# A graph network's edge stage: the near group's two-tile one-hots move from VectorE to GpSimd

## The chip, the cores and the metric

The kernel runs on one core of one Trainium2 chip. The metric is the device time of one execution in microseconds. Three runs took 5079.18, 5083.39 and 5089.1 us; the median is 5083.39 us.

## The reference, cut to what matters

Four graph layers with a residual and a layer norm each, over 6250 nodes of 128 features and 200,000 edges. The change lies in the fourth layer, which weighs every edge by an attention score:

```python
xc = x[row]                                   # features at an edge's source
xn = x[col]                                   # features at its destination
h = relu(xc @ W1[:d] + xn @ W1[d:] + b1)
mask = sigmoid(h @ W2 + b2)[:, 0]             # one weight for an edge
seg_sum = segment_sum(mask, row, n)
w = mask / (seg_sum[row] + 1e-09)
agg = segment_sum(w[:, None] * xn, row, n)    # weighted sum over a node's edges
out_emb = where(deg > 0, 0.5 * x + 0.5 * agg, x)
```

The two products with W1 are made once for each node before the edge stage (`u` for sources, `v` for destinations), so that an edge only needs `u[row] + v[col]`, the product with W2 along the features, and `xn`.

## The kernel before, in words

Edges are sorted into columns of 128; all edges of a column have their sources in one tile of 128 nodes. The function `edge_attention` takes the columns in steps of 12: three groups (`KINDS`) of `G` = 4 columns. Two groups are "far" (`FAR`, 0 and 1): the destinations of an edge can be any nodes, and GpSimd gathers their rows of 256 numbers (`v` and `x` side by side) from a table in HBM, one indirect DMA for a column, eight in a step (L1671). The third group is "near" (`NEARBY`, 2): all destinations of a column lie in two neighbouring tiles, whose `v` and `x` are kept in SBUF (`m.vx`), and TensorE looks them up by a matmul with a one-hot matrix.

The work is written out by hand, one queue of instructions for each engine, with semaphores between them. A plan in HBM tells each step's tiles and columns; the number of steps is read at run time. Steps 0 and 1 are written out, the others are a loop with two steps in its body, for the two homes `h` of the buffers.

What each engine does in a step, in its order:

- SyncE fetches the next step's lists, each spread over all partitions: three of low source rows (`lo`, L1685) and one of near destinations (`rel`, L1686), once VectorE has used the same home's last lists; and then a row of the plan (`steps`, L1678).
- GpSimd waits until VectorE has staged the row numbers of a far group (L1726) and issues its four gathers; it then does the same for the other far group. These gathers are for the step after the one that VectorE is in.
- VectorE loads the step's numbers into registers (L1641), stages the next step's row numbers (L1726), makes the next step's one-hots by edge (`hot`, L1733), and then goes through the three groups: it adds lookup and gathered row (far groups, L1767), scores four columns (L1777), makes the next step's one-hots by node (`hot_t`, L1737), and adds the weighted sums of the step before to their tiles (L1751). In the near group it also makes `hot_d` (L1740): for each of the two tiles one instruction over 128 x 512 that compares `rel` with the partition's number in that tile.
- TensorE goes through the groups too: lookups (far groups L1826, near group L1820 to L1822, where `hot_d` is the stationary side of L1820 and L1822), and behind each the weighted sums of the step before (L1837).
- ScalarE copies the near group's looked-up `x` out of PSUM (L1863), once the near lookups and the near sums of the step before are done, makes the weights (L1865), and scales the one-hots with them (L1871).

The semaphores that matter here: `s_rows` (row numbers staged), `s_u` (lookups of a group done), `s_agg` (sums of a group done), `s_hot_t` (one-hots by node done, in the near group `hot_d` included), `s_low` (lists landed). `hot_d` has one home: its next writer comes after the scores of the near group, so after its readers.

Of the kernel before, what the change touches and what calls it, by code (L numbers as in the profile page):

```python
# [4 lines left out]
F32 = mybir.dt.float32  # L5
# [4 lines left out]
ALU = mybir.AluOpType  # L10
# [3 lines left out]
P = 128  # L14
# [19 lines left out]
NEAR = GROUPS // 3  # L34
# [1559 lines left out]
def edge_attention(nc, m):  # L1594
# [6 lines left out]
    G = 4  # L1601
    FAR, NEARBY, KINDS = (0, 1), 2, (0, 1, 2)
    AW = D + 1
    ROW = 2 * D
    with ExitStack() as ctx:
        sb = lambda n, s, d: ctx.enter_context(nc.sbuf_tensor("ea_" + n, s, d))
        sem = lambda n: nc.alloc_semaphore("ea_" + n)
# [4 lines left out]
        spare = m.x_last[:, :, :].rearrange("p t d -> p (t d)")  # L1612
        GOT, NEAR = 4 * G * (ROW + 4), G * (D + 4)
        got = spare[:, 0:GOT].rearrange("p (h g k w) -> p h g k w", h=2, g=2, k=G)
        lo = sb("low_rows", [P, 2, 3, G * P], F16)
        rel = sb("near_rows", [P, 2, G * P], F16)
        hot = sb("onehot", [P, 2, 3, P, G], F16)
        hot_t = sb("onehot_t", [P, 3, G, P], F32)
        hot_d = spare[:, GOT + NEAR:GOT + NEAR + 2 * G * P].rearrange("p (a k e) -> p a k e", a=2, k=G)
        tail = lambda t: t[:, SCP:SCP + 3 * G * D].rearrange("p (g k d) -> p g k d", g=3, k=G)  # L1620
        hot_m = tail(m.slot_dst)
        near_x = spare[:, GOT:GOT + NEAR].rearrange("p (k w) -> p k w", k=G)
# [4 lines left out]
        psv = ctx.enter_context(nc.psum_tensor("ea_psv", [P, G, 2, D], F32))  # L1627
# [3 lines left out]
            sem(n) for n in ("v", "ones", "rows", "near_x", "add", "seen", "seen_sp", "seen_dve", "seen_pe", "read", "read_pe"))  # L1631
        s_hot_t, s_u, s_z, s_dot, s_mask, s_hot, s_hot_m, s_agg = (
            [sem(f"{n}{g}") for g in KINDS] for n in ("hot_t", "u", "z", "dot", "mask", "hot", "hot_m", "agg"))
        s_steps, s_low = ([sem(f"{n}{h}") for h in (0, 1)] for n in ("steps", "low"))
        s_got = [[sem(f"got{h}{g}") for g in FAR] for h in (0, 1)]
        block = ctx.enter_context(nc.Block())
# [25 lines left out]
        @block.gpsimd  # L1662
        def _(gp):
            def step(t, h, i, seen):
                for g in FAR:
                    gp.wait_ge(s_rows, t * 2 + (g + 1))
                    if seen >= 2:
                        gp.wait_ge(s_agg[g], t - 1)
                    gp.sem_inc(s_seen, 1)
                    for k in range(G):  # L1670
                        nc.gpsimd.indirect_dma_start(got[:, h, g, k, 0:ROW], None, m.table, bass.IndirectOffsetOnAxis(ap=row_s[:, h, g, k:k + 1], axis=0)).then_inc(s_got[h][g], 16)  # L1671
            nc.gpsimd.iota(ramp[:, :, :], pattern=[[1, P], [0, G]], base=0, channel_multiplier=0, allow_small_or_imprecise_dtypes=True).then_inc(s_ones, 1)
            turns(gp, step)

        @block.sync
        def _(sp):
            def fetch_steps(row, slot):
                sp.dma_start(steps[0:1, slot, :], m.plan[bass.ds(row, 1), :]).then_inc(s_steps[slot], 16)  # L1678

            def fetch_rows(slot, h):  # L1680

                base = load(sp, slot, 28, 4)
                for g in KINDS:
                    c = nc.s_assert_within(base[g], 0, SC, skip_runtime_bounds_check_because="the plan holds columns")
                    sp.dma_start(lo[:, h, g, :], m.low_rows[bass.ds(c, G), :].rearrange("(o a) b -> o (a b)", o=1).broadcast_to([P, G * P])).then_inc(s_low[h], 16)  # L1685
                sp.dma_start(rel[:, h, :], m.near_rows[bass.ds(c, G), :].rearrange("(o a) b -> o (a b)", o=1).broadcast_to([P, G * P])).then_inc(s_low[h], 16)  # L1686

            def step(t, h, i, seen):

                sp.wait_ge(s_steps[1 - h], i * 16 + (16 + 16 * h))  # L1690
                sp.sem_inc(s_seen_sp, 1)
                if seen >= 1:
                    for g in KINDS:
                        sp.wait_ge(s_hot_t[g], t)
                sp.sem_inc(s_seen_sp, 1)
                fetch_rows(1 - h, 1 - h)
                sp.wait_ge(s_read, t + 1)
                sp.sem_inc(s_seen_sp, 1)
                if seen >= 1:
                    sp.wait_ge(s_read_pe, t)  # L1700
                sp.sem_inc(s_seen_sp, 1)
                fetch_steps(t + 2, h)
            fetch_steps(0, 0)
            fetch_steps(1, 1)
            sp.wait_ge(s_steps[0], 16)
            fetch_rows(0, 0)
            turns(sp, step)

        @block.vector
        def _(dve):  # L1710
# [24 lines left out]
            def transposed(g, h, t=None):  # L1735
                flat = lambda x: x.rearrange("p k e -> p (k e)")
                ins = nc.vector.tensor_scalar(flat(hot_t[:, g, :, :]), lo[:, h, g, :], m.row_ids[:, 0:1], None, ALU.is_equal)  # L1737
                if g == NEARBY:
                    for a in (0, 1):
                        ins = nc.vector.tensor_scalar(flat(hot_d[:, a, :, :]), rel[:, h, :], m.row_ids[:, a:a + 1], None, ALU.is_equal)  # L1740
                ins.then_inc(s_hot_t[g], 1)

            def add(t, g, k, tile, home, seen):
# [62 lines left out]

        @block.tensor
        def _(pe):
            def lookups(t, g, tiles, first, seen):
                pe.wait_ge(s_hot_t[g], t + 1)  # L1810
                if seen >= 1:
                    pe.wait_ge((s_dot if g == NEARBY else s_z)[g], t)
                of = lambda table, v: table[:, bass.ds(v, 1), :].rearrange("p o w -> p (o w)")
                if g == NEARBY:
                    if seen >= 1:
                        pe.wait_ge(s_near_x, t)
                    for k in range(G):
                        near = [tile_at(first[k], NT - 2) + a for a in (0, 1)]
                        pair = lambda a: m.vx[:, bass.ds(near[a], 1), :, :].rearrange("p o c d -> p (o c d)")
                        nc.tensor.matmul(psv[:, k, :, :].rearrange("p c d -> p (c d)"), hot_d[:, 0, k, :], pair(0), start=True, stop=False)  # L1820
                        nc.tensor.matmul(psv[:, k, 0, :], hot_t[:, g, k, :], of(m.u, tile_at(tiles[k])), start=False, stop=False)  # L1821
                        ins = nc.tensor.matmul(psv[:, k, :, :].rearrange("p c d -> p (c d)"), hot_d[:, 1, k, :], pair(1), start=False, stop=True)  # L1822
                    ins.then_inc(s_u[g], 1)
                else:
                    for k in range(G):
                        ins = nc.tensor.matmul(psz[:, g, k, :], hot_t[:, g, k, :], of(m.u, tile_at(tiles[k])), start=True, stop=True)  # L1826
                    ins.then_inc(s_u[g], 1)
# [12 lines left out]
            def step(t, h, i, seen):  # L1840
                pe.wait_ge(s_steps[1 - h], i * 16 + (16 + 16 * h))
                pe.sem_inc(s_seen_pe, 1)
                v = load(pe, 1 - h, 0, 16)
                pe.sem_inc(s_read_pe, 1)
                for g in KINDS:
                    lookups(t, g, v[4 * g:4 * g + 4], v[12:16], seen)
                    if seen >= 1:
                        sums(t, g, 1 - h, (h + 1 + g) % 2, seen)

# [199 lines left out]
```

## Time and profile before

| | |
|---|---|
| median of three runs | 5083.39 us |
| the profiled execution, its own time | 5091.01 us |
| its span, first to last instruction | 5089.3 us |
| mean granted TensorE clock, share of full | 0.824 |
| TensorE busy (matmul) | 3860.5 us, 76% |
| VectorE busy | 3191.5 us, 63% |
| ScalarE busy | 2161.4 us, 42% |
| GpSimd busy | 1506.1 us, 30% |

The busy times are sums over all stages. The edge stage takes the last part of the span: its gathers and the instructions named above stand between some 2776 and 5002 us. There is 1.7 us of the profiled execution's time outside the span. In the rows below "idle" is the time in which an engine did nothing just before an instruction, and the arrow tells what ended most of it; "remote" stands where a semaphore was raised and no instruction of the profile had ended just before. "issue" is idle time in which the engine waited for nothing that the profile shows. Register, branch and semaphore instructions run on an engine's sequencer and are not counted as busy (DVEq is VectorE's).

### The profile page before, as it was taken

What the parts mean: (1) busy time and instruction counts of PE and PEld (TensorE: products, weight loads), DVE (VectorE), ACT (ScalarE), POOL (GpSimd) and SP (SyncE); (2) the same over time, 40 slices, a digit from 0 to 9 for tenths busy, and PEclk for the clock granted to TensorE, in tenths of its full rate; (3) what the DMA queues carried; (4) which work ended last, traced back from release to release, by engine and by line L of the source; (5) the groups of instructions that cost most, each with busy time, mean ns of one, the idle gap of its engine ahead of it and who ended that gap; (6) DMA issues with size and microseconds to landing.
All of it is one profiled execution on the core that took longest, in us unless ns stands there. A gap on an engine that the chain in (4) does not pass through costs nothing. (4 is left out here: it accounts for less than half of the span.)

```text
span 5089.3 us, 95769 instructions
## 1 busy us (share of the span) xinstructions
PE 3860.5 (76%) x20539; PEld 2661.8 (52%) x20540; DVE 3191.5 (63%) x13026; ACT 2161.4 (42%) x6722; POOL 1506.1 (30%) x1354
## 2 busy tenths in 40 slices
PE   5677755998999996896996767767777776777774
PEld 2276643333334443344445666666666666666663
DVE  8988877997888887003005555655655565565555
ACT  0087862666778886002004333333333333333334
POOL 0077741000000000002012445445444444544440
PEclk8755556999999998998998888788888788878876
DMA  0011120011122221884873333333333333333332
GB/s 27 1 7 7 7 51 15 36 51 66 73 88 95 95 101 54 301 304 160 304 246 101 95 94 98 95 92 99 95 95 95 97 95 92 99 95 94 96 95 42
DMA packets 223319, 490.20 MB, mean 96 GB/s; under 512 B 51737, under 2 KB 139696, under 8 KB 222880
## 3 DMA queue, kind: packets, MB, share of 16 engines
q1 hardware_dynamic: 156757, 342.16, 20.1%
q0 software_dynamic: 66336, 145.89, 10.8%
q14 instruction: 189, 1.55, 0.1%
q8 instruction: 37, 0.61, 0.1%
HBM read 388.91 MB, written 99.00 MB: 96 GB/s over the span
## 5 line engine op out<-in xcount | busy, mean ns | idle before, releaser
L1671 POOL DMA_INDIRECT xs<-edge_table,ea_row_stage x1088 | 1080.2, 993 | 1160.7 <-DVE ea_row_stage L1726 850.1
L1751 DVE TENSOR_TENSOR agg_t<-agg_t,ea_psa 128x129 f32 x1632 | 461.7, 283 | 862.9 <-remote 858.2
L1837 PE MATMUL ea_psa<-xs,slot_dst 128*128 128x129 f32 x3264 | 574.5, 331 | 421.7 <-DVE agg_t L1751 412.4
L1837 PEld LDWEIGHTS ea_psa<-xs,slot_dst 128*128 128x128 f32 x3264 | 519.8, 238 | 453.0 <-DVE agg_t L1751 441.0
L1226 PE MATMUL a_agg_ps<-a_adj_ring,parts 128*128 128x512 f16 (+1 forms) x2548 | 523.6, 369 | 47.4 <-DMA a_adj_ring<-adjacency 47.4
L1871 ACT ACTIVATE slot_dst<-ea_onehot,ea_mask 128x128 f32<-128x128 f16 x1632 | 534.8, 399 | 13.2
L1025 PE MATMUL ab_agg_ps<-ab_adj_stage,parts 128*128 128x512 f16 x1911 | 530.3, 388 | 0.0
L1826 PE MATMUL ea_psz<-parts,ea_onehot_t 128*128 x2176 | 341.8, 282 | 238.0 <-issue 218.0
L1865 ACT ACTIVATE ea_mask<-ea_dot,b 128x4 f32<-128x4 f32 x408 | 121.3, 297 | 833.2 <-issue 441.6
L450 ACT ACTIVATE dst_step<-iota,dst_low_bias 128x128 f16<-128x128 f16 x1188 | 357.6, 395 | 217.8 <-PEq L470 214.4
L1826 PEld LDWEIGHTS ea_psz<-parts,ea_onehot_t 128*128 128x128 f32 x2176 | 291.1, 194 | 279.3 <-issue 278.5
L1820 PE MATMUL ea_psv<-vx,xs 128*128 x1088 | 420.3, 476 | 2.7 <-DVE xs L1740 2.7
L1226 PEld LDWEIGHTS a_agg_ps<-a_adj_ring,parts 128*128 128x128 f16 x2548 | 242.1, 98 | 329.0 <-DMA a_adj_ring<-adjacency 48.2
L1098 ACT ACTIVATE ab_src_off<-iota,ab_neg_src 128x128 f16<-128x128 f16 x712 | 282.2, 396 | 301.6 <-PE ab_adj_ps L1046 139.7
L993 DVE TENSOR_SCALAR ab_dst_hot_middle<-iota,slot_dst 128x512 f16<-128x512 f16 x1218 | 392.1, 346 | 0.0
L1822 PE MATMUL ea_psv<-vx,xs 128*128 x1088 | 382.9, 439 | 0.0
L1132 ACT ACTIVATE ab_adj_stage<-ab_adj_ps 128x512 f16<-128x512 f32 x637 | 371.5, 604 | 17.4 <-PE ab_adj_ps L1051 15.5
L1366 POOL TENSOR_TENSOR parts<-xs,parts 128x896 f16<-128x896 f32 x7 | 13.2, 1881 | 1225.7 <-ACT parts L1360 1225.7
L1863 ACT ACTIVATE xs<-ea_psv 128x512 f32<-128x512 f32 x136 | 81.2, 597 | 650.4 <-remote 647.3
L1046 PE MATMUL ab_adj_ps<-ab_dst_hot_middle,ab_src_hot_middle 128*128 128x512 f16 x1218 | 338.0, 384 | 15.8 <-DVE ab_dst_hot_middle L993 5.9
L1025 PEld LDWEIGHTS ab_agg_ps<-ab_adj_stage,parts 128*128 128x128 bf16 x1911 | 190.4, 100 | 228.8 <-issue 19.4
L1821 PEld LDWEIGHTS ea_psv<-parts,ea_onehot_t 128*128 128x128 f32 x1088 | 263.5, 242 | 53.9
(379 smaller groups left out, 6869.0 us busy)
## 6 DMA issues: line engine op xcount, KB each, us to landing
a_adj_ring<-adjacency SPq DMA_DIRECT2D x182, 896.0 KB, 4.6
ea_low_rows<-low_rows SPq DMA_DIRECT2D x411, 128.0 KB
adjacency<-ab_adj_stage SPq DMA_DIRECT2D x91, 512.0 KB, 2.6
adjacency<-ab_adj_stage SPq DMA_DIRECT2D x91, 384.0 KB, 2.3
ea_near_rows<-near_rows SPq DMA_DIRECT2D x137, 128.0 KB
xs<-edge_table,ea_row_stage POOLq DMA_INDIRECT x1088
edge_table<-vx SPq DMA_DIRECT2D x12, 512.0 KB, 2.9
out<-vx SPq DMA_DIRECT2D x6, 448.0 KB
```

The lines of the kernel that those rows point to most:

```text
L450: ins = nc.scalar.activation(step[:, h, k, :], m.iota128h[:, :], ACT.Sign, bias=m.lo_bias[:, bass.ds(n * K + k, 1)])
L993: return nc.vector.tensor_scalar(dst[:, k, :], m.iota512[:, :], float(t * SPAN), m.slot_dst[:, bass.ds(c, 1)], ALU.add, ALU.is_equal)
L1025: ins = nc.tensor.matmul(agg_ps[:, :], lhs(r, t), stage[:, k, :], start=start and r == 0, stop=stop and r == parts - 1)
L1132: nc.scalar.activation(stage[:, k, :], ps[:, k, :], ACT.Copy, accum_out=col(m.out_deg, n * TG + k)).then_inc(s_taken[k], 1)
L1226: ins = nc.tensor.matmul(ps[:, h, 0:width], lhs(r, t), ring[:, g % SLOTS, k * DB:k * DB + width], start=t == 0 and r == 0, stop=t == NT - ...
L1671: nc.gpsimd.indirect_dma_start(got[:, h, g, k, 0:ROW], None, m.table, bass.IndirectOffsetOnAxis(ap=row_s[:, h, g, k:k + 1], axis=0)).then_ ...
L1751: ins = nc.vector.tensor_tensor(dst, dst, psa[:, home, k, 0:AW], ALU.add)
L1820: nc.tensor.matmul(psv[:, k, :, :].rearrange("p c d -> p (c d)"), hot_d[:, 0, k, :], pair(0), start=True, stop=False)
L1822: ins = nc.tensor.matmul(psv[:, k, :, :].rearrange("p c d -> p (c d)"), hot_d[:, 1, k, :], pair(1), start=False, stop=True)
L1826: ins = nc.tensor.matmul(psz[:, g, k, :], hot_t[:, g, k, :], of(m.u, tile_at(tiles[k])), start=True, stop=True)
L1837: ins = nc.tensor.matmul(psa[:, home, k, 0:AW], hot_m[:, g, k, :], what, start=True, stop=True)
L1871: ins = nc.scalar.activation(hot_m[:, g, k, :], hot[:, h, g, :, k], ACT.Copy, scale=mask[:, g, k:k + 1])
```

## The change

`hot_d` is made by GpSimd, in eight blocks of 128 x 128 a step: block (tile `g`, column `k`) directly behind the gather of far group `g`, column `k`. It gets two homes, in the third part of `m.parts`, which this stage doesn't use otherwise. Ahead of the first block of a step GpSimd waits for the step's lists and for the near lookups of two steps before. SyncE, before it fetches new lists, also waits for GpSimd's blocks; TensorE, before the near lookups, too. VectorE's two instructions over 128 x 512 go.

```diff
-        hot_d = spare[:, GOT + NEAR:GOT + NEAR + 2 * G * P].rearrange("p (a k e) -> p a k e", a=2, k=G)
+        third = m.parts[:, 2, :, :].rearrange("p t d -> p (t d)").bitcast(F32)
+        hot_d = third[:, 0:4 * G * P].rearrange("p (h a k e) -> p h a k e", h=2, a=2, k=G)
...
+        s_hot_d = sem("hot_d")
...
                     for k in range(G):
                         nc.gpsimd.indirect_dma_start(got[:, h, g, k, 0:ROW], None, m.table, bass.IndirectOffsetOnAxis(ap=row_s[:, h, g, k:k + 1], axis=0)).then_inc(s_got[h][g], 16)
+                        if g == k == 0:
+                            gp.wait_ge(s_low[h], i * 64 + 64)
+                            if seen >= 2:
+                                gp.wait_ge(s_u[NEARBY], t - 1)
+                            gp.sem_inc(s_seen, 1)
+                        ins = nc.gpsimd.tensor_scalar(hot_d[:, h, g, k, :], rel[:, h, k * P:(k + 1) * P], m.row_ids[:, g:g + 1], None, ALU.is_equal)
+                ins.then_inc(s_hot_d, 1)
...
                     for g in KINDS:
                         sp.wait_ge(s_hot_t[g], t)
+                    sp.wait_ge(s_hot_d, t)
...
                 ins = nc.vector.tensor_scalar(flat(hot_t[:, g, :, :]), lo[:, h, g, :], m.row_ids[:, 0:1], None, ALU.is_equal)
-                if g == NEARBY:
-                    for a in (0, 1):
-                        ins = nc.vector.tensor_scalar(flat(hot_d[:, a, :, :]), rel[:, h, :], m.row_ids[:, a:a + 1], None, ALU.is_equal)
                 ins.then_inc(s_hot_t[g], 1)
...
+                    pe.wait_ge(s_hot_d, t + 1)
                     for k in range(G):
...
-                        nc.tensor.matmul(psv[:, k, :, :].rearrange("p c d -> p (c d)"), hot_d[:, 0, k, :], pair(0), start=True, stop=False)
+                        nc.tensor.matmul(psv[:, k, :, :].rearrange("p c d -> p (c d)"), hot_d[:, h, 0, k, :], pair(0), start=True, stop=False)
```

## Rows read from the trace of the kernel before

**Rows 1.** The page's costliest groups: name, count | busy us, mean ns | idle before, releaser.
```profile
L1671 POOL DMA_INDIRECT xs<-edge_table,ea_row_stage x1088 | 1080.2, 993 | 1160.7 <-DVE ea_row_stage L1726 850.1
```
**Rows 2.** Waits from 2800 to 5000: who <- for whom: us, times, longest.
```profile
DVE agg_t L1751 <- remote: 850.9, 133, 7.7
POOL xs L1671 <- DVE ea_row_stage L1726: 831.8, 132, 6.6
```
**Rows 3.** Timeline of GpSimd, one step: start, duration, name, count [idle before it].
```profile
4012.41 0.94 POOL L1671 DMA_INDIRECT xs<-edge_table,ea_row_stage  x1 [6.52 <-DVE ea_row_stage L1726]
...
4014.99 1.16 POOL L1671 DMA_INDIRECT xs<-edge_table,ea_row_stage  x1 [0.30 <-issue]
4016.46 0.95 POOL L1671 DMA_INDIRECT xs<-edge_table,ea_row_stage  x1 [0.30 <-issue]
...
4021.63 0.95 POOL L1671 DMA_INDIRECT xs<-edge_table,ea_row_stage  x1 [0.30 <-issue]
4028.66 1.14 POOL L1671 DMA_INDIRECT xs<-edge_table,ea_row_stage  x1 [6.08 <-DVE ea_row_stage L1726]
```
**Rows 4.** Timelines of TensorE and ScalarE in the same step.
```profile
4018.25 0.60 PE L1822 MATMUL ea_psv<-vx,xs 128*128 x2
4018.68 1.05 PE L1837 MATMUL ea_psa<-xs,slot_dst 128*128 128x129 f32 x8
...
4024.23 0.60 ACT L1863 ACTIVATE xs<-ea_psv 128x512 f32<-128x512 f32 x1 [4.96 <-remote]
```
**Rows 5.** Timelines of GpSimd and ScalarE, last train and last step.
```profile
4978.68 0.95 POOL L1671 DMA_INDIRECT xs<-edge_table,ea_row_stage  x1 [0.30 <-issue]
...
4981.32 0.60 ACT L1863 ACTIVATE xs<-ea_psv 128x512 f32<-128x512 f32 x1 [4.37 <-remote]
...
4993.06 0.60 ACT L1863 ACTIVATE xs<-ea_psv 128x512 f32<-128x512 f32 x1 [0.58 <-PE ea_psa L1837]
```
**Rows 6.** Line L1863 from 2800 to 5000: count, ns min/median/max, first and last start.
```profile
L1863 ACT ACTIVATE xs<-ea_psv x134: 597/597/598, 2803.2 to 4993.1; 128x512 f32<-128x512 f32 x134
```
**Rows 7.** Timelines of ScalarE and GpSimd, a step whose train has a hole.
```profile
2967.44 0.60 ACT L1863 ACTIVATE xs<-ea_psv 128x512 f32<-128x512 f32 x1 [4.90 <-remote]
...
2974.86 0.94 POOL L1671 DMA_INDIRECT xs<-edge_table,ea_row_stage  x1 [1.85 <-issue]
...
2982.41 0.95 POOL L1671 DMA_INDIRECT xs<-edge_table,ea_row_stage  x1 [0.30 <-issue]
...
2984.97 0.60 ACT L1863 ACTIVATE xs<-ea_psv 128x512 f32<-128x512 f32 x1 [6.38 <-remote]
```
**Rows 8.** Timeline of VectorE from the near group's one-hots to the staged rows.
```profile
4026.51 0.87 DVE L1740 TENSOR_SCALAR xs<-ea_near_rows,row_ids 128x512 f32<-128x512 f16 x2
4027.30 0.28 DVE L1751 TENSOR_TENSOR agg_t<-agg_t,ea_psa 128x129 f32 x1
4027.63 0.29 DVE L1726 COPY ea_row_stage<-slot_dst 128x4 int32 x2
```
**Rows 9.** Line L1641 on VectorE's sequencer in the same stretch.
```profile
L1641 DVEq TENSOR_LOAD <-ea_steps x1: 1098/1098/1098, 4026.3 to 4026.3; - x1
```
**Rows 10.** Groups of GpSimd by form, and line L425 (ns min/median/max).
```profile
L112 POOL TENSOR_SCALAR_AFFINE_SELECT ident<-ones 128x128 f32<-128x128 f32 x1 | 0.3, 292 | 0.1
...
L1582 POOL TENSOR_TENSOR layer_y<-xs,b 128x128 f32<-128x128 f32 x1 | 0.5, 460 | 0.0
...
L425 POOL TENSOR_TENSOR record_rows<-both_parts x98: 307/685/6210, 249.5 to 700.2; 128x64 f32<-128x64 f32 x98
```
**Rows 11.** Timeline of GpSimd at the start of the program.
```profile
1.58 0.23 POOL L107 IOTA iota<- 128x128 f32 x1
1.77 0.13 POOL L108 IOTA row_id<- 128x1 f32 x1
```
**Rows 12.** SyncE's waits, 2800 to 5000; line L1671 there (ns min/median/max).
```profile
SPq L1694 <- DVE xs L1740: 1440.9, 132, 12.8
...
L1671 POOL DMA_INDIRECT xs<-edge_table,ea_row_stage x1058: 942/947/1172, 2799.5 to 4978.7; - x177
```

More of the change, by code:

```diff
@@ L1808, in _, with lookups @@
         def _(pe):
-            def lookups(t, g, tiles, first, seen):
+            def lookups(t, g, h, tiles, first, seen):
                 pe.wait_ge(s_hot_t[g], t + 1)
@@ L1819, in lookups @@
                         pair = lambda a: m.vx[:, bass.ds(near[a], 1), :, :].rearrange("p o c d -> p (o c d)")
-                        nc.tensor.matmul(psv[:, k, :, :].rearrange("p c d -> p (c d)"), hot_d[:, 0, k, :], pair(0), start=True, stop=False)
+                        nc.tensor.matmul(psv[:, k, :, :].rearrange("p c d -> p (c d)"), hot_d[:, h, 0, k, :], pair(0), start=True, stop=False)
                         nc.tensor.matmul(psv[:, k, 0, :], hot_t[:, g, k, :], of(m.u, tile_at(tiles[k])), start=False, stop=False)
-                        ins = nc.tensor.matmul(psv[:, k, :, :].rearrange("p c d -> p (c d)"), hot_d[:, 1, k, :], pair(1), start=False, stop=True)
+                        ins = nc.tensor.matmul(psv[:, k, :, :].rearrange("p c d -> p (c d)"), hot_d[:, h, 1, k, :], pair(1), start=False, stop=True)
                     ins.then_inc(s_u[g], 1)
@@ L1845, in step @@
                 for g in KINDS:
-                    lookups(t, g, v[4 * g:4 * g + 4], v[12:16], seen)
+                    lookups(t, g, h, v[4 * g:4 * g + 4], v[12:16], seen)
                     if seen >= 1:
```

## The prediction, made before the changed kernel was run

> **What bounds the kernel now.** The page's busy shares average stages with different limits, so I went first to its costliest groups. The dearest is the gather of the edge stage: 1088 on GpSimd, eight a step, so 136 steps [rows 1]. The same row gives 1160.7 us of idle time, mostly until VectorE stages row numbers (L1726). GpSimd is therefore no plain throughput limit: it works in a train of eight, then waits.
>
> The waits inside the stage show a ring [rows 2]. GpSimd waits 831.8 us for VectorE's L1726; VectorE waits 850.9 us before L1751, for something named "remote", so no instruction had just ended that could have released it.
>
> The timeline of one step tells what it is. The train starts at 4012.41, its gathers come every 1.25 us when undisturbed (0.95 and a gap of 0.30), and the last ends at 4022.58 [rows 3]. TensorE finishes the near lookups (L1822) at 4018.85 and the near sums (L1837) at 4019.73, which is all that L1863 waits for; yet L1863 starts only at 4024.23, after 4.96 us of idle time on ScalarE [rows 4], 1.65 us after the last gather's end. Two other places say that this is no accident. In the last step, when the last train had long ended at 4979.63, L1863 follows the near sums after an idle time of 0.58 us and that step takes 11.74 us, against 16.47 on average over the 133 intervals of L1863 [rows 5, 6]. And in a step where the train has a hole of 1.85 instead of 0.30 us, L1863 again starts 1.61 us after the last gather, and the step takes 17.53 us [rows 7]. So, as far as rows show it: while a train runs, what TensorE finishes for the near group is not seen, and **the length of the train goes into the step**.
>
> The ring in one step: L1863 at 4024.23, rows staged at 4027.63 (3.40), first gather at 4028.66 (1.03), a train of 10.2, then 1.65: 16.3 us.
>
> **The change, part by part.**
>
> *VectorE loses two one-hots of 128x512.* They are 0.79 us of a step, 4026.51 to 4027.30 [rows 8]. They do stand in the 3.40 us between L1863 and the staging of rows. But the staging waits for something else too: VectorE's load of the step's numbers from SBUF (L1641) runs on its sequencer from 4026.3 for 1.098 us, to 4027.4, and the copy L1726 starts at 4027.63, 0.23 us behind it [rows 8, 9]. The load started before the first of the two one-hots did, at 4026.51, with both still queued on the engine, so their removal should not bring it forward. One such load stands in every step. I take the gain on the ring as **0**; the bound on the other side is the whole 0.79 us, 136 x 0.79 = 107 us. L1751 behind the one-hots, and the sums on TensorE that wait for it, come up to 0.79 us earlier; the near lookups behind those end 5.4 us ahead of L1863 as it is [rows 4], so nothing comes of that.
>
> *GpSimd gains eight one-hots of 128x128 a step, one behind each gather.* Seven stand ahead of the last gather and lengthen the train; the eighth runs in the 1.65 us after it. The trace has no such operation on GpSimd. Bounds: below, nothing, if the block fits in the 0.30 us gap that follows each gather [rows 3]; above, the 685 ns median of a small two-input add (L425) that ran beside VectorE, though it took 307 ns at best and 6210 at worst [rows 10]. Between them lie a select by comparison of 128x128 at 292 ns and an add of 128x128 at 460 [rows 10]. The select is nearest: one tensor read, one comparison, f32 out. I take **0.292 us**, all of it in series, because the gap of 0.30 follows a gather's end even when that gather took 1.16 us [rows 3], so it looks like work that GpSimd must do after each gather, not like waiting for a clock. The sum: 7 x 0.292 = 2.04 us a step, x 136 = **278 us**.
>
> The Trainium skill (Perfetto Trace Analysis, "GPSIMD Engine Instruction") says that a GpSimd span should not be trusted, and the spacing of starts be used. Here an iota of 128x128 has a span of 0.23 us and the next instruction starts 0.19 us after it [rows 11], so the trace agrees; with that spacing the sum would be 7 x 0.19 x 136 = 181 us.
>
> *Waits added.* GpSimd waits, behind the first gather, for the fetched row lists and for the near lookups of two steps before. The lists of a step are issued by SyncE when VectorE is through with the same home's lists (L1740), and a whole step of 16 us lies between that and the train of the step that reads them. Queued behind this wait are the seven other gathers, so if it were late it would delay them all; I see nothing late, 0. SyncE's new wait, for GpSimd's blocks, asks for an earlier train than the one that runs; SyncE waits 1440.9 us on VectorE's L1740 already [rows 12], and will wait on L1737 instead, 0.79 us earlier; what it then issues, the next lists, three of low rows and one of near rows, starts that much sooner. TensorE's new wait asks for blocks that are made with the previous train, which ended before L1863, and the near lookups of the next step come after the copy L1726 that follows L1863 by 3.4 us. 0. The two homes lie in memory that the stage doesn't use otherwise.
>
> *Sum.* The profiled execution took 5091.0 us (span 5089.3). 5091.0 + 278 = 5369; that execution lies 7.6 over the median of the three runs, so against the median 5083.4 + 278 = **5361 us**.
>
> **The rivals.**
>
> *Hidden in the gap.* The 0.30 us are a pause of the queue, and the block fills it: 0 to 0.15 us each, 0 to 143 us, 5083 to 5226. For it: 0.292 fits in 0.30. Against: the gap keeps its length behind long gathers.
>
> *Blocked by VectorE.* The blocks read SBUF just when VectorE works through the two far groups, and they stretch as L425 did: 0.685 us gives 7 x 0.685 x 136 = 652 us, 5735. For it: gathers themselves range from 942 to 1172 ns [rows 12], the long ones beside L1737. Against: VectorE is idle through the later part of a train, its 850.9 us of waiting [rows 2]. The Trainium skill (SBUF — State Buffer, "Who interferes with whom") states that a VectorE operation with two inputs in SBUF and a GpSimd operation that reads SBUF shut each other out for the whole instruction, and L425's spread agrees.
>
> *The train lets TensorE through: faster.* Whatever hides TensorE's results during a train may need it to be dense. With 0.29 us of other work behind each gather they could come out in between. Then L1863 would no longer wait for the end, row numbers would be staged before the train is over, and GpSimd alone would set the pace: 8 x (1.25 + 0.29) = 12.3 us, above the 11.74 of the step without a train. 136 x (16.47 - 12.3) = 567, 4516 us; 4960 and less if it helps only in part. It decides as soon as the near sums are seen one gather early. For it: the step without a train. Against: the 0.30 us gaps, and even the hole of 1.85 us early in a train, didn't bring L1863 forward.
>
> *VectorE's time was on the ring after all.* Blocks hidden, load brought forward by 0.79: 107 us off, 4976.
>
> **How the numbers follow.** Forecast (block 0.15 to 0.60, 5226 to 5654): 0.50. Hidden: 0.16, of which 0.06 is within 10 us of now. Blocked, over 5654: 0.11. Train lets through: 0.15. VectorE's time: 0.08. Faster by over 0.2% (what a measurement of this kernel can just tell) is 0.15 + 0.08 = 0.23, the same 0.06, slower 0.10 + 0.50 + 0.11 = 0.71. From 4960 to 5700 lie the forecast, the hidden case, VectorE's time and a little of the other two, some 0.8; the forecast's own range is 5226 to 5654.
>
> **What would show it.** Right: starts of gathers 1.5 to 1.6 us apart, trains of 12.2 us, L1863 still about 1.65 us behind the last gather, the copy L1726 still 3.4 us behind L1863 with VectorE idle before it. Wrong on the price: gathers still 1.25 apart (hidden), or blocks of 0.6 us and more (blocked). Wrong on the mechanism: L1863 starting before the last gather, and GpSimd no longer waiting for L1726; or the copy closer than 3.4 us to L1863.

## The result, and the profile after

The kernel after took 4947.45 us (median of 8 runs, 4943.95 to 4952.05), the kernel before 5084.21 us on the same chip (8 runs, 5079.18 to 5092.27). The ratio is 0.973, 95% interval 0.972 to 0.9741: faster by 2.7%, where 5361 us had been forecast. It lies on the other side of no change, and just outside the range, whose lower end was 4960.

First the page's groups of the kernel after (name, count | busy us, mean ns | idle before, releaser):

```profile
L1673 POOL DMA_INDIRECT xs<-edge_table,ea_row_stage x1088 | 1142.6, 1050 | 196.4 <-issue 176.6
L1828 PE MATMUL ea_psv<-vx,parts 128*128 x1088 | 487.5, 543 | 545.0 <-POOL parts L1679 545.0
L1679 POOL TENSOR_SCALAR parts<-ea_near_rows,row_ids 128x128 f32<-128x128 f16 x1088 | 734.6, 675 | 37.3
```

The gather's row answers to [rows 1]. Its idle time fell from 1160.7 to 196.4 us, and what is left is nearly all "issue", 0.17 us per gather: GpSimd waits for others only in 19.8 of these 196.4 us. The new row, L1679, is the block; it takes 675 ns in the mean. TensorE now waits 545 us for these blocks.

The waits between 2800 and 4500 us (who <- for whom: us, times, longest):

```profile
PE ea_psv L1828 <- POOL parts L1679: 432.5, 110, 5.3
DVE agg_t L1758 <- PE ea_psa L1845: 378.7, 98, 4.8
ACT xs L1871 <- PE ea_psa L1845: 257.8, 98, 3.6
POOL xs L1673 <- issue: 142.7, 839, 0.2
POOL xs L1673 <- DVE ea_row_stage L1736: 7.1, 43, 0.2
```

The same waits of the kernel before, in the same stretch of time:

```profile
DVE agg_t L1751 <- remote: 660.1, 103, 7.7
POOL xs L1671 <- DVE ea_row_stage L1726: 649.6, 103, 6.6
```

"remote" is gone. What VectorE and ScalarE wait for is now TensorE's own instruction (L1845), which has just ended; and GpSimd's 649.6 us of waiting for row numbers have become 7.1, 0.17 a time.

One step, in the timelines of GpSimd, TensorE, ScalarE and VectorE (start, duration, engine, line, count [idle before it]):

```profile
4019.80 1.05 POOL L1673 DMA_INDIRECT xs<-edge_table,ea_row_stage  x1 [0.17 <-issue]
4020.89 0.63 POOL L1679 TENSOR_SCALAR parts<-ea_near_rows,row_ids 128x128 f32<-128x128 f16 x1
4021.68 1.03 POOL L1673 DMA_INDIRECT xs<-edge_table,ea_row_stage  x1 [0.17 <-issue]
4022.75 0.62 POOL L1679 TENSOR_SCALAR parts<-ea_near_rows,row_ids 128x128 f32<-128x128 f16 x1
4023.55 1.03 POOL L1673 DMA_INDIRECT xs<-edge_table,ea_row_stage  x1 [0.17 <-issue]
...
4022.51 1.05 PE L1845 MATMUL ea_psa<-xs,slot_dst 128*128 128x129 f32 x8
...
4007.03 0.60 ACT L1871 ACTIVATE xs<-ea_psv 128x512 f32<-128x512 f32 x1 [2.41 <-PE ea_psv L1830]
...
4023.67 0.60 ACT L1871 ACTIVATE xs<-ea_psv 128x512 f32<-128x512 f32 x1 [2.45 <-PE ea_psa L1845]
...
4010.43 0.34 DVE L1736 COPY ea_row_stage<-slot_dst 128x4 int32 x2 [0.78 <-issue]
```

Undisturbed gathers start 1.87 to 1.88 us apart. The near sums on TensorE end at 4023.56, L1871 starts at 4023.67, with a gather running. In the kernel before, the same copy waited from 4019.73 to 4024.23, 4.5 us, until the train was over [rows 4]. The copy that stages row numbers still comes 3.40 us behind L1871 (4007.03 to 4010.43), and VectorE stands idle for 0.78 us ahead of it.

The lines of L1871 and L1679 (count, ns min/median/max, first and last start):

```profile
L1871 ACT ACTIVATE xs<-ea_psv x136: 597/597/598, 2773.0 to 4856.9; 128x512 f32<-128x512 f32 x136
L1679 POOL TENSOR_SCALAR parts<-ea_near_rows,row_ids x1088: 624/629/1154, 2751.5 to 4848.9; 128x128 f32<-128x128 f16 x182
```

A step is (4856.9 - 2773.0) / 135 = 15.44 us, against 16.47 [rows 6]. Eight pairs on GpSimd, each a gather of 1.050 us in the mean, a block of 0.675 and gaps of 0.17 and 0.04, make 8 x 1.935 = 15.5: that is all of it, and GpSimd is the bound now.

### The profile page after: what moved, and what is told of

It reads as the page before. It is cut to its first block and busy times, and to the rows that moved or that the text cites. A ratio compares the mean times of both kernels' runs of the same rounds, so it can differ in the third digit from the quotient of the medians.

```text
span 4953.7 us, 96922 instructions
## 1 busy us (share of the span) xinstructions
PE 3806.5 (77%) x20539; PEld 2599.8 (52%) x20540; DVE 3171.7 (64%) x12752; ACT 2160.7 (44%) x6722; POOL 2302.2 (46%) x2442
## 3 DMA queue, kind: packets, MB, share of 16 engines
q0 software_dynamic: 66336, 145.89, 10.9%
q14 instruction: 189, 1.55, 0.1%
## 5 line engine op out<-in xcount | busy, mean ns | idle before, releaser
L1673 POOL DMA_INDIRECT xs<-edge_table,ea_row_stage x1088 | 1142.6, 1050 | 196.4 <-issue 176.6
L1828 PE MATMUL ea_psv<-vx,parts 128*128 x1088 | 487.5, 543 | 545.0 <-POOL parts L1679 545.0
L1679 POOL TENSOR_SCALAR parts<-ea_near_rows,row_ids 128x128 f32<-128x128 f16 x1088 | 734.6, 675 | 37.3
L1828 PEld LDWEIGHTS ea_psv<-vx,parts 128*128 128x128 f32 x1088 | 280.9, 273 | 618.5 <-issue 570.4
L1845 PE MATMUL ea_psa<-xs,slot_dst 128*128 128x129 f32 x3264 | 445.3, 279 | 18.6 <-DVE agg_t L1758 13.1
L1845 PEld LDWEIGHTS ea_psa<-xs,slot_dst 128*128 128x128 f32 x3264 | 407.1, 192 | 51.4 <-DVE agg_t L1758 41.2
L1830 PE MATMUL ea_psv<-vx,parts 128*128 x1088 | 422.7, 479 | 0.0
L1132 ACT ACTIVATE ab_adj_stage<-ab_adj_ps 128x512 f16<-128x512 f32 x637 | 372.0, 605 | 17.3 <-PE ab_adj_ps L1051 15.5
L1784 DVE SCALAR_TENSOR_TENSOR slot_src<-slot_src,w 128x128 f32<-128x128 f32 x1088 | 325.0, 317 | 0.1
L1829 PEld LDWEIGHTS ea_psv<-parts,ea_onehot_t 128*128 128x128 f32 x1088 | 288.4, 265 | 66.3
L425 POOL TENSOR_TENSOR record_rows<-both_parts 128x64 f32<-128x64 f32 x98 | 182.8, 1866 | 294.4 <-ACT both_parts L456 294.4
```

Source lines behind the costliest of these rows:

```text
L1132: nc.scalar.activation(stage[:, k, :], ps[:, k, :], ACT.Copy, accum_out=col(m.out_deg, n * TG + k)).then_inc(s_taken[k], 1)
L1679: ins = nc.gpsimd.tensor_scalar(hot_d[:, h, g, k, :], rel[:, h, k * P:(k + 1) * P], m.row_ids[:, g:g + 1], None, ALU.is_equal)
L1845: ins = nc.tensor.matmul(psa[:, home, k, 0:AW], hot_m[:, g, k, :], what, start=True, stop=True)
```

## The experiments

What had to be told apart at first: is it what stands between the gathers that lets TensorE's results through (theory), or VectorE's relief or the new homes (rival)? "The hold" is the time between the end of TensorE's near sums and the moment at which VectorE and ScalarE go on. The step is read in each run from the line of the near copy (L1863 of before), first and last start over 135 intervals; the waits are those between 2800 and 4500 us throughout, where the kernel before has 660.1 us, 103 times, for VectorE's add "<- remote".

**A tiny memset behind every gather (e1).**

```diff
+                    if g == 0 and seen >= 2:
+                        gp.wait_ge(s_idle, t - 1)
+                        gp.sem_inc(s_seen, 1)
                     for k in range(G):
                         nc.gpsimd.indirect_dma_start(...)
+                        ins = nc.gpsimd.memset(idle[:, h, g * G + k:g * G + k + 1], 0.0)
+                ins.then_inc(s_idle, 1)
```

> The kernel before, with one GpSimd memset of 128x1 behind each of the eight gathers of a step; VectorE still makes the near group's one-hots, and nobody reads what the memset writes. Theory (the dense train): what holds back TensorE's results in the kernel before is a train of gathers with nothing of GpSimd's own between them, so any GpSimd operation between two gathers lets them through. It expects no near lookup, sum or far lookup that is seen 2.7 to 5 us late, and the step set either by GpSimd, 8 x (1.03 + 0.17 + about 0.1 to 0.3) = 10.4 to 12 us, or by the ring of VectorE, TensorE and ScalarE at about 12 to 13 us: 4340 to 4600 us in all. Rival (the new homes, or VectorE's relief, lift the hold): here neither is changed, so the step stays at 16.4 us or grows by 8 x 0.1: 5080 to 5200 us.

Measured: 5101.55 us, ratio 1.0034 (1.0022 to 1.0047). The hold stays, 16.60 us a step; so "any GpSimd operation" falls. GpSimd's timeline says why it tests less than meant:

```profile
4018.91 0.95 POOL L1676 DMA_INDIRECT xs<-edge_table,ea_row_stage  x1 [0.19 <-issue]
4019.86 0.11 POOL L1677 MEMSET ea_idle<- 128x1 f32 x1
4020.16 0.95 POOL L1676 DMA_INDIRECT xs<-edge_table,ea_row_stage  x1 [0.19 <-issue]
```

The memset's 0.11 us fits into the gap of 0.30, which shrinks to 0.19: the starts stay 1.25 us apart.

**The kernel after without its blocks (e2).**

```diff
                     for k in range(G):
                         nc.gpsimd.indirect_dma_start(...)
+                        if seen >= 2:
+                            continue
...
-                ins.then_inc(s_hot_d, 1)
+                if seen < 2:
+                    ins.then_inc(s_hot_d, 1)
```

with SyncE's and TensorE's waits for the blocks set to the constant 2.

> The kernel after, with GpSimd making the blocks in the first two steps only; these near one-hots then serve all steps, so the eight blocks of each later step are left out, while VectorE's relief and the two homes in the third part stay. The dense train expects the hold to come back, the step at 16.3 to 16.5 us, and 5060 to 5100 us (VectorE's relief being worth nothing). The rival (homes or VectorE's relief lift the hold) expects the step to be free and shorter than the one of after, since GpSimd has 8 x 0.65 us less: 10 to 12.5 us, 4300 to 4600 us.

Measured: 5071.51 us (one run; before 5084.21), 16.29 us a step. The waits of this kernel:

```profile
DVE agg_t L1759 <- remote: 639.1, 103, 6.7
POOL xs L1673 <- DVE ea_row_stage L1737: 627.9, 103, 6.6
```

The hold is back, 639.1 of 660.1 us, with VectorE relieved and both homes in place. The rival is out, and VectorE's 0.79 us a step are worth 5084.21 - 5071.51 = 12.7 us by this one run, 0.09 us a step. In this kernel too the copy follows the near copy by 3.39 us.

**One memset in a train (e3), and one signal of the queue behind each gather (e5).**

```diff
+                        if g * G + k == 3:
+                            ins = nc.gpsimd.memset(idle[:, h, 0:1], 0.0)
```

> The kernel before, with one memset of 128x1 in a step, behind the fourth gather alone, so that the train falls into two halves of four. If a break lets through all that is waiting, TensorE's near lookups are seen at the break, at the latest 4 x 1.2 = 5 us after the train began, and the step is shorter by some 3 to 4 us: 4500 to 4750 us. If the whole train must be loose, the second half still holds the sums and the step stays at 15 to 16.4 us: 4900 to 5080 us. The rival (homes or VectorE's relief) expects no change: 5080 us.

```diff
                         nc.gpsimd.indirect_dma_start(...)
+                        gp.sem_inc(s_seen, 1)
```

> The kernel before, with GpSimd's queue raising a semaphore behind each gather: an instruction of the sequencer between the gathers, none of the engine. If what lets TensorE's results through is an operation that the engine itself executes, nothing changes: 5070 to 5110 us, step 16.4 us. If the sequencer's turning to any other instruction is enough, the step falls as with the memset: 4340 to 4600 us. If only the cadence of the gathers counts, it moves by as much as the signals stretch the train, with 8 x 0.05 us hardly at all.

Measured: 5092.65 and 5097.58 us (one run each), both 16.49 us a step, hold unchanged (662.1 and 662.5 us). Like e1, neither changes the spacing, so both fit whatever counts the spacing.

What was left: the bytes of the gathers, their spacing, or a long operation of the engine. Four runs separate them.

**Gathers of an eighth of a row (e6).**

```diff
-got[:, h, g, k, 0:ROW], None, m.table, ...
+got[:, h, g, k, 0:ROW // 8], None, m.table.rearrange("n (a w) -> (n a) w", a=8), ...
```

The row numbers stay the same; each now picks a piece of 32 numbers of the table.

> The kernel before, whose gathers fetch an eighth of each row (32 of 256 numbers; the rest of the tile keeps what lay there, so the sums are of other data). Number and cadence of the gathers stay as they are, their bytes fall from 134 KB to 17 KB each. A break that is short (the 0.11 us memset) did not lift the hold, so either the gathers' bytes or the closeness of the gathers as such makes it. Theory of the bytes: TensorE's results come in time, the step falls to 10.5 to 12.5 us and the time to 4300 to 4550 us. Theory of the closeness (the work of issuing): the hold stays, the step is 16.0 to 16.5 us, the last data landing at most 0.5 us earlier: 5020 to 5090 us.

Measured: 5084.45 us (one run; before 5079.89), 16.48 us a step. The queue's row on the page (packets, MB, share of 16 engines) and the wait, with the queue's row of the kernel before first:

```profile
q0 software_dynamic: 66336, 145.89, 10.8%
...
q0 software_dynamic: 48928, 21.11, 3.5%
...
DVE agg_t L1751 <- remote: 657.9, 103, 7.7
```

21.11 MB in place of 145.89, fewer packets too, and the hold is as it was, 657.9 us against 660.1. The bytes are out.

**Sixteen signals behind each gather (e7).**

```diff
+                        for _ in range(16):
+                            gp.sem_inc(s_seen, 1)
```

> The kernel before, with sixteen instructions of GpSimd's sequencer (raises of a semaphore that nobody waits for) behind each gather: the gathers come further apart, and the engine itself does nothing in between. One such instruction did not change the spacing of 1.25 us; sixteen at an estimated 0.03 to 0.06 us each, of which about one gather's 0.95 us may run ahead, leave 1.25 to 1.9 us. Theory of the spacing: at 1.6 us or more the hold goes as in the kernel after, step 13 to 15.5 us, 4600 to 4950 us; at less than 1.4 us it stays (5084 to 5250 us). Theory of the long operation (only an operation that keeps the engine itself busy between gathers lifts the hold): the hold stays at any spacing, and the step grows by 8 times the extra spacing: 5084 plus 136 x 8 x the extra, up to 5750 us.

Measured: 4829.54 us (one run), 0.951 of the time before, 14.55 us a step; gathers start 1.71 us apart. No "remote" is left among the waits:

```profile
POOL xs L1671 <- issue: 778.0, 930, 3.3
DVE slot_src L1769 <- DMA xs<-edge_table,ea_row_stage: 369.2, 126, 4.2
```

VectorE now waits for the gathered data, so the gathers' pace sets the step. Nothing was given to GpSimd's engine, VectorE does all its old work, and the hold is gone: **it is the spacing of the gathers**, not what GpSimd's engine does in it.

**Half blocks, the other half on VectorE (e8).**

```diff
-ins = nc.gpsimd.tensor_scalar(hot_d[:, h, g, k, :], rel[:, h, k * P:(k + 1) * P], m.row_ids[:, g:g + 1], None, ALU.is_equal)
+n = (g * G + k) * P // 2
+ins = nc.gpsimd.tensor_scalar(hot_d[:, h, 0, :, :].rearrange("p k e -> p (k e)")[:, n:n + P // 2], rel[:, h, n:n + P // 2], m.row_ids[:, 0:1], None, ALU.is_equal)
...
+if g == NEARBY:
+    ins = nc.vector.tensor_scalar(flat(hot_d[:, h, 1, :, :]), rel[:, h, :], m.row_ids[:, 1:2], None, ALU.is_equal)
```

> The kernel after, with half of the work given back: GpSimd makes only the first tile's one-hot, in eight blocks of 128x64, and VectorE makes the second tile's in one instruction of 128x512. GpSimd's block should take about 0.35 us, so a pair of gather and block 1.5 to 1.6 us. If a spacing of 1.5 us is wide enough for TensorE's results, GpSimd still sets the pace and the step falls to 8 x 1.55 = 12.4 us, or to the ring without hold of about 13 us: 4500 to 4650 us, less than both kernels. If the hold begins somewhere between 1.25 and 1.9 us and is not over at 1.55, the train of 12.4 us goes into the step and it comes out at 17 to 18.5 us: 5200 to 5400 us.

Measured: 4792.99 us, ratio 0.9433 (0.9417 to 0.9449), 14.29 us a step. Free of the hold, but outside both times that were expected, as the block is dearer than the 0.35 us taken. The two lines of GpSimd:

```profile
L1673 POOL DMA_INDIRECT xs<-edge_table,ea_row_stage x1088: 1012/1031/1296, 2746.8 to 4687.5; - x182
L1680 POOL TENSOR_SCALAR parts<-ea_near_rows,row_ids x1088: 462/467/992, 2748.0 to 4688.6; 128x64 f32<-128x64 f16 x182
```

With 629 ns for 128 columns and 467 for 64, a block costs 2.5 ns a column and about 305 ns whatever its width. And a gather behind a block takes 1.03 us in the median, not the 0.947 of the gathers before [rows 12].

**A memset of 128x128 (e9).** As e1, into memory that the stage doesn't use otherwise, 128 columns wide.

> The kernel before, with one memset of 128x128 behind each gather, whose result nobody reads, into the homes that the blocks of after have. The memset should take 0.15 to 0.35 us, the pair 1.3 to 1.5 us. If the spacing decides and the limit lies below it, the step falls to 12 us and the time to 4400 to 4550 us; if the limit lies above, the hold stays and the step grows by 8 x 0.05 to 0.25 us: 5130 to 5360 us. Beside the half blocks it tells whether the kind of operation counts (reading operands against writing alone) or only the time that it takes.

Measured: 4831.66 us (one run), 14.61 us a step, starts 1.33 to 1.34 us apart where undisturbed. A case between the two that were expected:

```profile
DVE agg_t L1759 <- remote: 465.9, 104, 7.3
```

The hold is there in most steps and shorter, and the time lies 5% below that of before. So the hold doesn't go in one jump.

**Twelve, thirteen and fourteen signals (e10 to e12).** The edit of e7 with another number.

> The kernel before, with twelve raises of a semaphore that nobody waits for behind each gather. In the run with sixteen, one took 0.078 us of GpSimd's sequencer and gathers started every 1.71 us, so sixteen and a constant of 0.46 us; twelve should give 1.40 us. Theory of the spacing, with the limit below 1.40: no hold, GpSimd sets the pace, the step is 8 x 1.40 + 0.85 (what was over in the run with sixteen) = 12.05 us, against 14.53 there: 4830 - 136 x 2.5 = 4490 us. With a limit above 1.40: hold for all or part of the steps as with the 128x128 memset at 1.34 us (14.5 us a step, 4832 us) or as in the kernel before plus 8 x 0.15 us: 4830 to 5250 us.

> The same with thirteen raises: gathers every 1.47 us. Without hold the step is 8 x 1.47 + 0.85 = 12.6 us and the time 4830 - 136 x 1.9 = 4570 us; with the hold in all or part of the steps 4830 to 5300 us.

> The same with fourteen raises: gathers every 1.55 us. Without hold the step is 8 x 1.55 + 0.85 = 13.25 us and the time 4830 - 136 x 1.28 = 4655 us; with the hold in all or part of the steps 4830 to 5350 us. Across the three and the run with sixteen, the theory of the spacing expects one limit: above it the time falls in proportion as the spacing falls (87 us for each signal less), below it it jumps up. The theory of the long operation is out already, as sixteen signals lifted the hold with no operation of the engine's.

Measured, beside 5053.32 of the kernel before on that chip: 4752.57 (ratio 0.9401), 4781.37 (0.946) and 4723.37 us (0.9344, 0.9329 to 0.936); 14.03, 14.21 and 13.80 us a step. All three missed: no hold to speak of ("remote" stands at 6.3 us, 10 times with twelve signals, and not at all with more), but no step of 12 to 13.3 us either. GpSimd's timeline with fourteen:

```profile
4008.39 0.94 POOL L1671 DMA_INDIRECT xs<-edge_table,ea_row_stage  x1 [0.61 <-issue]
4010.60 0.94 POOL L1671 DMA_INDIRECT xs<-edge_table,ea_row_stage  x1 [1.27 <-issue]
4014.69 0.94 POOL L1671 DMA_INDIRECT xs<-edge_table,ea_row_stage  x1 [3.14 <-issue]
```

Between ordinary gaps of 0.61 stand pauses of 1.27 and 3.14 us in which GpSimd waits for nothing that the profile shows. A spacing made of queue instructions brings pauses of its own, so these runs can't be put on one scale with the memsets.

**Memsets of 256 and 384 columns, and one behind every second gather (e13 to e15).** As e9, with one home of memory and so a wait for the last memset of the step before, ahead of each step's first gather.

```diff
+                    if g == 0 and seen >= 1:
+                        gp.wait_ge(s_idle, t)
+                        gp.sem_inc(s_seen, 1)
```

> The kernel before, with one memset of 128x256 behind each gather, whose result nobody reads. The memsets of 128x1 and 128x128 took 0.11 and 0.22 us, so this one should take 0.33 us and gathers start every 0.95 + 0.33 + 0.17 = 1.45 us. If the hold is over at that spacing, the step is 8 x 1.45 + 0.85 = 12.45 us and the time 5084 - 136 x (16.47 - 12.45) = 4537 us. If it is still there in part, as at 1.34 us (14.54 us a step), the step stays at 14 to 15.5 us: 4750 to 4950 us.

> The same with 128x384: memset 0.44 us, gathers every 1.56 us. Without hold the step is 8 x 1.56 + 0.85 = 13.3 us and the time 5084 - 136 x 3.15 = 4656 us; with it in part 14 to 16 us a step, 4750 to 5020 us. If the 13.8 us that fourteen signals gave at 1.55 us came from the signals' own pauses in the queue (about 3 us in every second step), this run comes out lower than that one's 4723 us; if from something else in the ring, as high.

> The same memset of 128x384, but only behind every second gather, so that starts of gathers lie 1.25 and 1.56 us apart in turn, 1.40 in the mean. If the mean counts, it does as twelve signals at 1.40 would without their pauses: 8 x 1.40 + 0.85 = 12.1 us where the hold is over at 1.40 (4485 us), or 14 to 15 us where it is not (4750 to 4900 us). If the closest pair counts, the hold stays as at 1.25 us throughout: 16.5 to 17.7 us a step, 5090 to 5250 us.

Measured: 4699.14 (ratio 0.9257, 0.9241 to 0.9272), 4708.27 (0.9268, 0.9252 to 0.9283) and 4895.63 us (0.9644, 0.961 to 0.9678); steps of 13.55, 13.71 and 15.02 us. The waits, in order 256, 384, every second:

```profile
DVE agg_t L1759 <- remote: 257.2, 89, 5.3
POOL xs L1677 <- DVE ea_row_stage L1734: 148.7, 92, 3.1
```

```profile
POOL xs L1677 <- POOL parts L1678: 98.2, 125, 0.8
```

```profile
DVE agg_t L1760 <- remote: 489.1, 111, 6.3
```

At 1.45 us (256) the hold is there in part, and the time lies between the two that were expected. At 1.55 (384) it is gone, but GpSimd stands 0.79 us a step for the wait that the experiment itself added, and the time is 52 us above the 4656 expected. One memset in two gathers (1.25 and 1.55 in turn) acts neither as its closest pair, 660.1 us of hold at 1.25, nor as its mean of 1.40, which would lie between 465.9 at 1.34 and 257.2 at 1.45: with 489.1 us it stands between the two, although its step of 15.02 us is close to the 14 to 15 named for the mean.

**The same with that wait behind the first gather (e16, 384 columns; e17, 320).**

```diff
                         nc.gpsimd.indirect_dma_start(...)
+                        if g == k == 0 and seen >= 1:
+                            gp.wait_ge(s_idle, t)
+                            gp.sem_inc(s_seen, 1)
+                        ins = nc.gpsimd.memset(idle[:, g * G + k, :], 0.0)
+                ins.then_inc(s_idle, 1)
```

> The kernel before with the 128x384 memset behind every gather, the wait for the last memset of the step before standing behind the first gather instead of ahead of it. In the run with the wait ahead, GpSimd stood still 0.79 us for it in 132 of the steps seen; if GpSimd's pace sets the step, all of that comes back: 13.67 - 0.75 = 12.9 us, 4708 - 136 x 0.75 = 4606 us. If another part of the ring (VectorE, TensorE) sets it, the time stays at 4690 to 4710 us.

> The same with 128x320: memset 0.385 us, gathers every 1.50 us. If the hold is over at 1.50, the step is shorter by 8 x 0.055 = 0.44 us than with 384: 4545 us where that one gives 4606. If it is back in part, releases that the profile shows as remote appear again, and the time is above that of 384: 4610 to 4720 us.

Measured, beside 5059.17 of the kernel before: 4626.36 us, ratio 0.9144 (0.9132 to 0.9157), and **4579.97 us, ratio 0.9054 (0.9041 to 0.9066)**; 13.05 and 12.71 us a step. Of e14's wait, 0.66 of the 0.75 us expected come back. The narrower memset gains 46 us of the 61 expected, with a trace of the hold left. GpSimd's timeline with 320 columns, and its "remote":

```profile
4000.68 0.38 POOL L1678 MEMSET parts<- 128x320 f32 x1
4001.24 0.95 POOL L1674 DMA_INDIRECT xs<-edge_table,ea_row_stage  x1 [0.17 <-issue]
4002.18 0.39 POOL L1678 MEMSET parts<- 128x320 f32 x1
4002.73 0.95 POOL L1674 DMA_INDIRECT xs<-edge_table,ea_row_stage  x1 [0.16 <-issue]
...
DVE agg_t L1759 <- remote: 11.1, 6, 3.2
```

Gathers start 1.49 us apart where undisturbed, 11.1 us of hold are left of 660.1, and 8 x 1.49 = 11.9 us of the step's 12.71 are GpSimd's pairs. This kernel, the old one with eight memsets that nobody reads, beats both: ratio 0.9054, where the kernel after has 0.973.

Memsets and blocks on one scale (starts where undisturbed):

| between two gathers | starts, us | VectorE's add <- remote, us | step, us |
|---|---|---|---|
| nothing (before) | 1.25 | 660.1 | 16.47 |
| memset 128x1 | 1.25 | 669.7 | 16.60 |
| 384 columns, every second | 1.25 / 1.55 | 489.1 | 15.02 |
| memset, 128 columns | 1.34 | 465.9 | 14.61 |
| memset, 256 | 1.45 | 257.2 | 13.55 |
| memset, 320 (late wait) | 1.49 | 11.1 | 12.71 |
| memset, 384 (late wait) | 1.55 | 0 | 13.05 |
| half block | 1.70 | 0 | 14.29 |
| block (after) | 1.87 | 0 | 15.44 |

Below 1.49 us a step is paid for by the hold, above it by GpSimd's pace; the kernel after stands far above. The rows differ in more than the memset's width: the added wait stands ahead of the first gather with 256 columns and behind it with 320 and 384, so how much of the fall from 257.2 to 11.1 us the 0.04 us of spacing make was not separated.

## Why the prediction was wrong

**The step that failed: "the length of the train goes into the step".** It was read off a kernel in which every train has its gathers 1.25 us apart, and in that form it holds only there: at 1.34 us the hold is already shorter. The block was then added to the train as if the rule came with it: 278 us slower. The runs showed the opposite: spacing the gathers to 1.87 us takes the hold away, 660.1 us of waiting to none, and the step falls from 16.47 to 15.44 us. The rival "the train lets TensorE through" had the condition right (the train has to be dense) and got 0.15. What was set against it, the hole of 1.85 us in one train [rows 7], said less than it seemed to. The hole ends at 2974.86; the near sums of that step, in TensorE's timeline of the kernel before, come later, among gathers that are dense again:

```profile
2978.04 1.05 PE L1837 MATMUL ea_psa<-xs,slot_dst 128*128 128x129 f32 x8
```

The near group's lookups and sums ended only after the hole, so it had nothing of theirs to let through.

**The price of a block: 0.292 us taken, 0.629 in the median and 0.675 in the mean measured.** The select of 128x128 was the wrong neighbour; the upper bound from L425 (0.685) was the better one, though not for the reason that the rival gave, disturbance by VectorE: 0.624 is already the shortest of 1088 blocks. VectorE took 0.79 us for two one-hots of 512 columns [rows 8], 0.77 ns a column with all fixed cost in it; GpSimd's 2.5 ns a column are over three times that, and each block costs some 305 ns besides. The Trainium skill (GPSIMD Engine Reference, "Elementwise — side-by-side cycle accounting") gives about 2.6 cycles an element for GpSimd against 1 for VectorE, its 2.6 for an operation with two tensor inputs. A block has one, so these runs don't test that figure.

**The spacing: 1.25 + 0.29 = 1.54 taken, 1.87 measured.** Besides the block's price, two small terms moved in opposite directions: the gather itself went from 0.947 to 1.033 us in the median, and the gap ahead of it from 0.30 to 0.17. That the gap "looks like work that GpSimd must do after each gather" holds at most for the 0.17 us that stay: with every operation tried behind the gather the gap shrinks, and the 0.11 us memset vanished in it.

**The two failures together.** With the mechanism mended and the price left, the sum is the rival's, 8 x 1.54 = 12.3 us a step and 4516 us. Memsets at 1.49 and 1.55 us gave 12.71 and 13.05 us, some 0.7 over eight spacings: the rival left out the longer gathers and memsets among the eight and the turn from one train to the next. The steps as measured account for the result: (16.47 - 15.44) x 136 = 140 us off 5091.0 are 4951, and the profiled execution of after took 4955.7.

**What held.** VectorE's relief was costed at nothing because of its load (L1641), and the copy still follows the near copy by 3.40 us with VectorE idle for 0.78 ahead of it; e2, with the relief and the homes alone, is 12.7 us faster of the 107 that stood as the bound. GpSimd's new waits cost nothing: its idle time is "issue" but for 19.8 us in the whole stage. SyncE's and TensorE's new waits were wrongly seen: they were to find blocks made long before, and with trains that follow each other without a pause they end last instead, 545 us on TensorE and, on SyncE, in its row below (waits from 2800 to 4857 us), 1242 us. As GpSimd sets the pace, neither is what the step is made of.

```profile
SPq L1704 <- POOL parts L1679: 1242.0, 132, 10.4
```

The Trainium skill's rule on VectorE and GpSimd shutting each other out (SBUF — State Buffer, "Who interferes with whom") had a rival of its own, 0.685 us a block on that ground. The trace of after bears out a small part of it. In the timelines of GpSimd and VectorE a block beside the two-input one-hots of L1743 takes 1.01 us, where undisturbed ones take 0.63:

```profile
4010.82 1.01 POOL L1679 TENSOR_SCALAR parts<-ea_near_rows,row_ids 128x128 f32<-128x128 f16 x1
...
4010.68 1.19 DVE L1743 TENSOR_TENSOR ea_onehot<-ea_src_low,ea_ramp 128x512 f16<-128x512 f16 x3
```

Over all blocks such delays come to the distance of the mean from the median, 0.05 us each; how much of it this rule makes is not separated.

**What stays open.** How closely spaced gathers keep TensorE's results from being seen is not shown. It isn't the bytes (e6), nor what GpSimd's engine does in between (e7), nor VectorE's relief or the homes (e2). Nor is it TensorE's clock: the near sums take 1.05 us in the step with the hold [rows 4] as in the one without, above, and the mean granted clock from 2800 to 4500 us is 0.81 of 2.4 GHz before and 0.83 after. Gathers of fewer rows were not tried.

TensorE itself is held up, too. In the step of [rows 4] its next lookups (L1826) stop in the middle of a group of eight, with nothing to wait for, and go on just before L1863 is released at 4024.23. In the kernel before, the waits from 2800 to 4500 us and TensorE's timeline:

```profile
PE ea_psz L1826 <- issue: 168.0, 230, 1.9
...
4021.85 0.27 PE L1826 MATMUL ea_psz<-parts,ea_onehot_t 128*128 x1 [0.21 <-issue]
4022.55 0.37 PE L1826 MATMUL ea_psz<-parts,ea_onehot_t 128*128 x1 [0.44 <-issue]
4023.99 0.74 PE L1826 MATMUL ea_psz<-parts,ea_onehot_t 128*128 x5 [1.07 <-issue]
```

These pauses shrink with the hold: 18.5 us with the memset of 128 columns, 11.0 with 256, none in the kernel after. So whether news of finished results is late, or something stops TensorE along with it, is open as well.

With twelve signals the hold was nearly gone though neighbours stood down to 1.40 us apart, and with 256 columns, at 1.45, it was there in part. So the spacing of neighbours isn't the whole measure; the pauses of 0.9 us and more in the signals' trains may be the rest, which no run here separates.

## What to carry to other kernels

A rule read from one operating point ("the train's length goes into the step") holds for that point: before adding work to a stage, ask which rate the stall behind it depends on, and try the cheapest change of that rate. Where results of one engine are seen late by a time that ends with a train on another engine, "remote" with no instruction that just ended, try early on what it costs to space that train out: here eight useless memsets of 0.38 us gave 9.5%, over three times what the useful blocks did. And where the trace has no row for an operation on an engine, the dearer neighbour deserves as much weight as the one with the likeliest name.

## What the runs showed of the hardware

- While gathers on GpSimd start 1.25 us apart, what TensorE has finished is seen late; VectorE waits for it up to 7.7 us at a time, and TensorE's own next lookups pause (168.0 us). The hold shrinks with the spacing (660, 466, 257, 11 us of waiting at 1.25, 1.34, 1.45, 1.49) and is gone at 1.55. Cutting the gathers' bytes to an eighth (e6) changed nothing.
- GpSimd makes a one-hot (f16 in, f32 out) in 0.467 us for 64 columns and 0.629 for 128; a memset takes 0.113 us for one column, 0.218 for 128, 0.326 for 256, 0.433 for 384.
- A memset of 0.11 us behind a gather leaves the starts 1.25 us apart: it goes into the gap of 0.30, of which 0.19 stay (e1, 0.3% slower in all); behind wider memsets and blocks 0.17 stay.
- A single signal on GpSimd's queue behind each gather leaves the spacing as it is (e5, one run of 5097.58 us against 5084.21); with fourteen there are pauses of 1 to 3 us (e12).
